# Attention: diagonal blocks over all 512 columns summed by TensorE, and the rows of negated maxima copied by VectorE in place of ScalarE

## The edit

Three things are altered together.

- The exponentials and sums of the units ("low") stop short of the diagonal: only whole units of 512 keys below the query's group, 112 to a head in place of 144. The diagonal blocks are instead computed and exponentiated over all 512 queries, and an extra set of matmuls with a matrix `lone` (zeros, and ones in the denominator's column) adds their unmasked entries from column r*128 on to the denominator. GpSimd writes the masked piece into a buffer of its own, `kept`, in place of the ring buffer.
- The three rows of negated maxima are copied by VectorE in place of ScalarE.
- `head_order` has lengths and places to match, so every engine's order is laid down anew.

```diff
@@ def low_width(u):
-    return max(0, min(KC, P * (i + 1) - KC * c))
+    return KC if c < i // TPC else 0
...
@@ def head_order():
-    kinds = {"pe": ("row", "turn", "unit", "block", "value"), "act": ("rowcopy", "low", "exp", "weight"),
-             "dve": ("negate", "zcopy", "zraw", "max", "total"),
+    kinds = {"pe": ("row", "turn", "unit", "block", "value"), "act": ("low", "exp", "weight"),
+             "dve": ("negate", "rowcopy", "zcopy", "zraw", "max", "total"),
...
         if kind == "value":
-            return 1000 if BLOCKS[x * QUAD][2] is None else 700
+            return 600 if BLOCKS[x * QUAD][2] is None else 1300
...
@@ gpsimd
                     elif kind == "mask":
-                        r = BLOCKS[x][2]
+                        g, _, r = BLOCKS[x]
                         pool.wait_ge(prob_ready, FREE + h * NBL + x + 1)
-                        blk = prob[:, x % RING, r * P:(r + 1) * P]
-                        nc.gpsimd.tensor_tensor(blk, blk, keep[:], ALU.mult).then_inc(masked, 1)
+                        if r == 0:
+                            n = TURN[g] - NKEPT
+                            wait_for(pool, valued, h if n >= 0 else h - 1, NQ, LAST_QUAD[GROUPS[n]] + 1)
+                        nc.gpsimd.tensor_tensor(kept[:, TURN[g] % NKEPT, r], prob[:, x % RING, r * P:(r + 1) * P],
+                                                keep[:], ALU.mult).then_inc(masked, 1)
@@ scalar
-                    elif kind == "rowcopy":
-                        act.wait_ge(neg_T, FREE + h * NCH + TURN[x] + 1)
-                        nc.scalar.copy(q[QK_ROWS:, b, x * CH:(x + 1) * CH],
-                                       ring_bank("row", x)[QK_ROWS:ROWS, :]).then_inc(row_ready, 1)
                     elif kind == "exp":
-                        w = block_width(x)
...
-                        nc.scalar.activation(prob[:, x % RING, 0:w], ring_bank("block", x)[:, 0:w], ACT.Exp
+                        nc.scalar.activation(prob[:, x % RING], ring_bank("block", x)[:], ACT.Exp
                                              ).then_inc(prob_ready, 1)
@@ vector
+                    elif kind == "rowcopy":
+                        dve.wait_ge(neg_T, FREE + h * NCH + TURN[x] + 1)
+                        nc.vector.tensor_copy(q[QK_ROWS:, b, x * CH:(x + 1) * CH],
+                                              ring_bank("row", x)[QK_ROWS:ROWS, :]).then_inc(row_ready, 1)
@@ tensor
-                        nc.tensor.matmul(ring_bank(kind, x)[:, 0:w], k[:, b, kb * P:(kb + 1) * P],
-                                         q[:, b, g * CH:g * CH + w], start=True, stop=True).then_inc(block_scored, 1)
+                        nc.tensor.matmul(ring_bank(kind, x)[:], k[:, b, kb * P:(kb + 1) * P],
+                                         q[:, b, g * CH:(g + 1) * CH], start=True, stop=True).then_inc(block_scored, 1)
...
                             for j, g, kb, r in quad:
                                 col = kb % TPC * VW
+                                nc.tensor.matmul(zacc[col:col + VW, r * P:CH], lone[:], prob[:, j % RING, r * P:CH],
+                                                 start=False, stop=False)
+                            for j, g, kb, r in quad:
+                                col = kb % TPC * VW
                                 if r > 0:
                                     nc.tensor.matmul(zacc[col:col + VW, 0:r * P], vh[:, b, kb, :],
                                                      prob[:, j % RING, 0:r * P], start=False, stop=False)
 
                                 last = nc.tensor.matmul(zacc[col:col + HD, r * P:(r + 1) * P], vh[:, b, kb, 0:HD],
-                                                        prob[:, j % RING, r * P:(r + 1) * P], start=False, stop=True)
+                                                        kept[:, TURN[g] % NKEPT, r], start=False, stop=True)
```

More of the change, by code:

```diff
@@ L912 @@
 NB = 2
+NKEPT = 2
 LAG = 6
@@ L1096, in bank_before @@
             return (h, u - d) if u >= d else (h - 1, u - d + NU)
-def block_width(j):
-    r = BLOCKS[j][2]
-    return CH if r is None else (r + 1) * P
 def head_order():
     HEADS, ANCHOR = 6, {"pe": ("unit", 0), "act": ("low", LOWS[0]), "dve": ("max", 0), "pool": ("split", GROUPS[0])}
-    kinds = {"pe": ("row", "turn", "unit", "block", "value"), "act": ("rowcopy", "low", "exp", "weight"),
-             "dve": ("negate", "zcopy", "zraw", "max", "total"),
+    kinds = {"pe": ("row", "turn", "unit", "block", "value"), "act": ("low", "exp", "weight"),
+             "dve": ("negate", "rowcopy", "zcopy", "zraw", "max", "total"),
              "pool": ("split", "mask", "lift", "part", "zout", "vnext")}
@@ L1132, in long @@
         if kind == "low":
-            return 236 + 0.833 * low_width(x)
+            return 236 + 0.833 * KC
         if kind in ("block", "exp"):
-            return 20 + 0.41 * block_width(x) if kind == "block" else 66 + 0.833 * block_width(x)
+            return 20 + 0.41 * CH if kind == "block" else 66 + 0.833 * CH
         if kind == "value":
-            return 1000 if BLOCKS[x * QUAD][2] is None else 700
+            return 600 if BLOCKS[x * QUAD][2] is None else 1300
         return length[kind]
@@ L1166, in needs @@
         if kind == "mask":
-            return [at("exp", h, x)]
+            n = place[kind] // TPC - NKEPT
+            return [at("exp", h, x), at("value", n // NCH, LAST_QUAD[GROUPS[n % NCH]]) if n >= 0 else 0]
         if kind == "value":
@@ L1233, in attend @@
         keep = sb("keep", [P, P])
+        kept = sb("kept", [P, NKEPT, TPC, P])
+        lone = sb("lone", [P, VW])
         neg_c = sb("neg_c", [P, 2, NT, NKC])
@@ L1343, in _ @@
                 for tile, value in ((vh[:], 0.0), (k[QK_ROWS:, :, :], 1.0), (zeros[:], 0.0), (neg3[:], 0.0),
-                                    (sums_c[:], 0.0), (neg_c[:], 0.0)):
+                                    (sums_c[:], 0.0), (neg_c[:], 0.0), (lone[:], 0.0)):
                     own.done(nc.gpsimd.memset(tile, value))
@@ L1348, in _ @@
                                                  fill=0.0, base=0, channel_multiplier=1))
+                own.done(nc.gpsimd.memset(lone[:, HD:HD + 1], 1.0))
                 nc.gpsimd.memset(vh[:, :, :, HD:HD + 1], 1.0).then_inc(const_ready, 1)
@@ L1409, in run @@
                         i, c = UNITS[x]
-                        w = low_width(x)
                         if x == LOWS[0]:
@@ L1413, in run @@
                         act.wait_ge(unit_max, FREE + h * NU + x + 1)
-                        ps = S[S_BANK[x]][:, 0:w]
+                        ps = S[S_BANK[x]][:]
                         nc.scalar.activation(ps, ps, ACT.Exp, bias=neg_c[:, b, i, c:c + 1],
```

## What the kernel has to compute

```python
qk = jnp.einsum('bhqd,bhkd->bhqk', q, k)
qk = qk / jnp.float32(np.sqrt(s))
p = jax.nn.softmax(qk, axis=-1)
mask = jnp.triu(jnp.ones((s, s), dtype=p.dtype), k=0)
p = p * mask
z = jnp.einsum('bhqk,bhkd->bhqd', p, v)
```

## Where the time went without the edit

| | before |
|---|---|
| median of 3 runs | 5207.48 us (5204.07 to 5210.32) |
| profiled execution, its own time | 5205.8 us |
| its span | 5204.1 us |
| TensorE busy | 4501.3 us, 86% |
| VectorE busy | 4360.4 us, 84% |
| ScalarE busy | 3719.8 us, 71% |
| GpSimd busy | 1500.3 us, 29% |
| mean granted TensorE clock | 0.956 of full speed |

### Profiler output for the unedited kernel

One profiled execution on the slowest core, in us unless ns is written; L12 is line 12 of the kernel. 1 busy time (PEld: TensorE's weight loads), 2 busy tenths in 40 slices (PEclk: granted clock), 3 DMA queues, 4 the chain that ended last, 5 costly groups with the idle time before them and its releaser, 6 DMA issues. The chain is left out here.

```text
span 5204.1 us, 85002 instructions
## 1 busy us (share of the span) xinstructions
PE 4501.3 (86%) x21170; PEld 2136.1 (41%) x21170; DVE 4360.4 (84%) x7543; ACT 3719.8 (71%) x8794; POOL 1500.3 (29%) x2053
## 2 busy tenths in 40 slices
PE   6888888778778999899898998998989998399998
PEld 2333333335653233333333333333333332288887
DVE  5999999966556999999999999999999997466654
ACT  4555555522433999999999999999999998344443
POOL 3676666633001011111111111111111111444432
PEclk8999999999888899999999999999999999699999
DMA  3444444420004011011101110111001100312111
GB/s 123 132 132 129 132 131 131 134 81 21 7 13 109 1 15 16 2 15 15 16 1 16 15 16 2 16 15 16 10 8 15 15 3 1 92 56 70 56 63 52
DMA packets 201607, 246.26 MB, mean 47 GB/s; under 512 B 82979, under 2 KB 112550, under 8 KB 197686
## 3 DMA queue, kind: packets, MB, share of 16 engines
q1 hardware_dynamic: 198118, 234.55, 17.6%
q10 hardware_dynamic: 3024, 6.34, 0.4%
HBM read 219.07 MB, written 21.76 MB: 46 GB/s over the span
## 5 line engine op out<-in xcount | busy, mean ns | idle before, releaser
L1445 DVE TENSOR_REDUCE a_neg_c<-a_S 128x1 f32<-128x512 f32 x4096 | 2505.6, 681 | 86.1 <-PE a_S L1491 81.3
L1415 ACT ACTIVATE a_S<-a_S,a_neg_c 128x512 f32<-128x512 f32 (+3 forms) x2304 | 1565.4, 690 | 75.8 <-DVE a_neg_c L1445 67.3
L1491 PE MATMUL a_S<-a_k,a_q 96*128 96x512 bf16 x4096 | 1268.1, 390 | 231.6 <-ACT a_S L1415 176.4
L1429 ACT ACTIVATE a_prob<-a_B 128x512 f32<-128x512 f32 (+3 forms) x2304 | 1349.6, 630 | 55.9 <-PE a_B L1505 51.3
L1505 PE MATMUL a_B<-a_q,a_k 99*128 99x512 bf16 (+3 forms) x2304 | 798.3, 364 | 55.5 <-ACT a_prob L1429 21.0
L1491 PEld LDWEIGHTS a_S<-a_k,a_q 96*128 96x128 bf16 x4096 | 345.6, 99 | 1101.0 <-ACT a_S L1415 930.6
L1377 POOL TENSOR_TENSOR a_prob<-a_prob,a_keep 128x128 f32<-128x128 f32 x512 | 228.6, 454 | 1863.2 <-ACT a_prob L1429 1858.8
L400 DVE TENSOR_TENSOR_SCAN m_h<-m_dA,m_h_end,m_dBx 128x512 f32<-128x512 f32 x512 | 625.2, 1262 | 31.3 <-PE m_Y L499 18.1
L1415 ACT ACTIVATION_READ_ACCUMULATOR a_S<-a_S,a_neg_c 128x1 f32 x2304 | 626.1, 272 | 1.4
L253 POOL TENSOR_TENSOR m_h<-m_h,m_crep 128x1024 f32<-128x1024 f32 x256 | 602.4, 2353 | 37.8 <-POOL m_h_end L249 1.9
L499 PE MATMUL m_Y<-m_h,ident 128*128 128x512 f32 x1024 | 504.5, 627 | 101.0 <-POOL m_h L253 100.9
(11 more groups left out here) (323 smaller groups left out, 6073.4 us busy)
## 6 DMA issues: line engine op xcount, KB each, us to landing
m_brep<-bc_states SPq DMA_DIRECT2D x256, 256.0 KB, 3.2
m_crep<-bc_states SPq DMA_DIRECT2D x256, 256.0 KB, 3.2
x_cw<-expert_weights SPq DMA_DIRECT2D x128, 256.0 KB, 3.2
parts<-p_parts SPq DMA_DIRECT2D x48, 256.0 KB, 2.5
a_q<-parts SPq DMA_DIRECT2D x96, 128.0 KB, 6.1
a_k<-parts SPq DMA_DIRECT2D x96, 128.0 KB, 6.6
X<-in_L_attn_x SPq DMA_DIRECT2D x4, 1024.0 KB, 11.0
tail_x<-in_x_tiles SPq DMA_DIRECT2D x8, 512.0 KB, 3.8
```

Source lines behind the costliest of these rows:

```text
L1415: nc.scalar.activation(ps, ps, ACT.Exp, bias=neg_c[:, b, i, c:c + 1], accum_out=sums_c[:, b, i, c:c + 1]).then_inc(low_summed, 1)
L1429: nc.scalar.activation(prob[:, x % RING, 0:w], ring_bank("block", x)[:, 0:w], ACT.Exp).then_inc(prob_ready, 1)
L1445: nc.vector.tensor_reduce(neg_c[:, b, i, c:c + 1], S[S_BANK[x]][:], AX.X, ALU.max, negate=True).then_inc(unit_max, 1)
L1491: nc.tensor.matmul(S[S_BANK[x]][:], q[0:QK_ROWS, b, i * P:(i + 1) * P], k[0:QK_ROWS, b, c * KC:(c + 1) * KC], start=True, stop=True).then_ ...
```

## Expected

VectorE and ScalarE were taken to share the attention's bound, leaving VectorE: 168.5 us busy plus 3.5 idle makes 172 us a head, 1.1 more, times 16 is +18 us: 5225 us, range 5175 to 5285 us.

## On the chip

The kernel now needs 1.1% more time.

The changed kernel takes 5266.6 us (median of 4 runs, 5263.18 to 5268.39), the kernel before 5208.65 us beside it. The ratio is 1.011, with a 95% interval of 1.0098 to 1.0123: 58 us slower.

What follows compares the result with a forecast made beforehand.

Steps and rivals of the forecast that it cites:

- VectorE would be the bound, and ScalarE would stop being one: Attention: VectorE's work becomes 168.5 us a head; ScalarE loses a net 13 to 18 us and stops being a bound.
- ScalarE's terms: Attention, a head: 32 exponentials fewer, 16 to 18 us; 8 copies fewer, 4.6 us; wider blocks add at most 8 us.
- The price of a copy: Negated-maxima copies on VectorE: 0.6 us each, 4.9 us a head, from the maxima's 0.612 and the accumulator copy's 0.684 us.
- the forecast of the total: VectorE's busy time in the attention becomes 168.5 us a head, from 163.6, by gaining the 8 copies.
- the idle time: VectorE's idle time in the attention falls from 7.3 to 3.5 us a head, new waits for the row products included.
- the case for a faster kernel: ScalarE starved VectorE: idle 1 us, head 169.5 us, kernel about 5185 us; chance of faster by over 0.2%: 0.30.
- TensorE was put too high: TensorE in the attention reaches about 162 us a head from 154.3, still below VectorE but with less slack.
- The extra pass: TensorE's one more pass of the diagonal quads: 0.5 us net for each of 8 quads, 4 us a head.
- The wider blocks: TensorE gains 8 x 768 score columns a head: 12 x 0.38 = 4.6 us at most.

## Afterwards

### Why the prediction was right in direction and too low in size

The changed kernel is 58 us slower; the forecast was 5225 us, 18 more than before. The main cause of the 58 us is the eight copies a head (the rows of negated maxima) that moved to VectorE, the engine whose queue bounds the attention. With the copies put back on ScalarE and the rest of the change kept, the kernel took 5203.0 us, 64 us less; with the copies alone moved in the kernel before, it took 5294.08 us, 83 us more. The diagonal part alone (wider blocks, fewer sums, the extra matmuls) is worth 6 us, the other way. Busy times and idle times below are us a head, from the 2400 us in the middle of the attention; 16 heads make the kernel's.

**That VectorE would be the bound, and ScalarE would stop being one, was right.** The forecast put VectorE at 168.5 us of work a head and let ScalarE lose 13 to 18 us. Measured were 168.4 us, and 14.3 us less on ScalarE (164.4 to 150.1). ScalarE's terms were off both ways: 16 to 18 us for the 32 sums, where leaving them out of the kernel before took 13.4 us from it (164.4 to 151.0), and up to 8 us more for the wider blocks, where the diagonal part alone ended only 4.1 us above that (155.1).

**The price of a copy was too low.** The forecast took 0.6 us a copy, from the maxima and from the copy of the accumulator. The timeline of VectorE in the changed kernel shows how the new copy is dearer (start, length, operation):

```profile
2542.81 0.69 DVE L1441 TENSOR_REDUCE a_neg_c<-a_S 128x1 f32<-128x512 f32 x1 [1.52 <-PE a_S L1491]
2543.53 0.70 DVE L1455 CAST a_q<-a_B 3x512 bf16<-3x512 f32 x1
2544.26 3.08 DVE L1441 TENSOR_REDUCE a_neg_c<-a_S 128x1 f32<-128x512 f32 x5
2547.37 0.70 DVE L1455 CAST a_q<-a_B 3x512 bf16<-3x512 f32 x1
2548.10 1.29 DVE L1441 TENSOR_REDUCE a_neg_c<-a_S 128x1 f32<-128x512 f32 x2
2549.30 0.68 DVE L1452 COPY a_zT<-a_zacc 128x512 f32<-128x512 f32 x1
2549.90 1.28 DVE L1441 TENSOR_REDUCE a_neg_c<-a_S 128x1 f32<-128x512 f32 x2
```

From one maximum to the next over a CAST pass 1.45 us (2542.81 to 2544.26). Two maxima follow each other at 0.61, so the copy costs 0.84 us. The COPY of the accumulator begins 0.09 us before the maxima ahead of it have ended and costs 0.60 us; the CAST begins 0.03 us after the instruction ahead has ended, and the next begins 0.03 us after it. Eight copies are 6.7 us a head, not 4.9. Of these the gaps of 0.03 us count as idle, 0.5 us a head; the rest, 6.2 us, is busy time. The two pairs of kernels that differ in the place of the copies (and so in their order) bear it out: VectorE was busy 6.2 us a head more in the changed kernel (162.2 to 168.4) and 5.7 more in the kernel before (163.4 to 169.1). That the forecast of the total was met to 0.1 us is luck: the diagonal part took 1.2 us from VectorE's busy time, which the forecast didn't have. A maximum lasted 681 ns in both kernels, but took 0.608 us of the queue in place of 0.612 (2198.5/3617 and 2208.1/3608): 1.1 us a head from more overlap. That this comes from fewer waits for scores (69 in 2400 us, before 191) is likely, not shown.

**The step that failed most is the idle time.** The forecast let VectorE's idle time fall by 3.8 us a head (7.3 to 3.5), because ScalarE got out of the way; it fell by 1.6 (6.9 to 5.3). VectorE's busy time grew as forecast, so the head grew by 3.4 us (170.3 to 173.7) and not by 1.1: 16 x 2.3 = 37 of the 42 us that the forecast was too low. Idle time was not mostly ScalarE's: the kernel before without its sums on the diagonal, with 13.4 us a head less for ScalarE and an order of its own, kept 6.1 of the 6.9 us. Nearly half of what is left comes once every two heads, where the loop turns: 3.01 us in one piece and 1.52 us shortly after, 2.3 us a head.

```profile
2536.82 0.69 DVE L1441 TENSOR_REDUCE a_neg_c<-a_S 128x1 f32<-128x512 f32 x1 [3.01 <-PE a_S L1491]
```

Relieving ScalarE doesn't take that stop away. At the same turn VectorE waited 2.21 us in the kernel before, and 2.88 us in that kernel without the sums on the diagonal, with ScalarE relieved:

```profile
2518.70 0.69 DVE L1445 TENSOR_REDUCE a_neg_c<-a_S 128x1 f32<-128x512 f32 x1 [2.21 <-PE a_S L1491]
```

```profile
2514.70 0.69 DVE L1445 TENSOR_REDUCE a_neg_c<-a_S 128x1 f32<-128x512 f32 x1 [2.88 <-PE a_S L1491]
```

The second, shorter wait does differ between the kernels. Even the best kernel of the set, with the copies on ScalarE and less work for TensorE, kept 4.9 us. For the same reason the case for a faster kernel, idle time down to 1 us a head and 5185 us, wasn't near.

**The worth of taking work from ScalarE was small, and the extra pass of TensorE took most of it.** With the copies on ScalarE the diagonal part without its extra matmuls (and so without that part of the denominator) took 5160.84 us, 52 us under the kernel before beside it, and with them 5203.0. The matmuls make the last product of a group later, and VectorE, with its fixed order, stands before the copy of the accumulator: 40.6 us in the 2400 us, against 14.6 without them. With the copies on VectorE the same matmuls cost 6 us, within the intervals of both runs, and that wait isn't there. In the changed kernel VectorE comes to the accumulator late enough: here the last product ends at 2548.85, and the copy begins at 2549.30 (above).

```profile
2548.24 0.61 PE L1536 MATMUL a_zacc<-a_kept,a_vh 128*16 128x128 f32 x4
```

All 111 copies of the 2400 us begin 0.16 to 0.49 us after that end (median 0.37); without the extra matmuls, in the same order, the median is 1.03. So the two parts don't add up: -6 and +83 would make 77, and together they cost 58.

**TensorE was put too high**: 162 us forecast, 157.4 measured. The extra pass was put at 4 us; it added 2.6 us in the changed kernel (154.8 to 157.4) and 3.4 with the copies on ScalarE (151.9 to 155.3). The wider blocks were put at up to 4.6 us; the changed kernel without the extra pass was only 1.1 above the kernel before (153.7 to 154.8), in another order.

**What stays open**: how much of each difference belongs to the order of the instructions. The changed kernel with two assumed lengths set back, the work being the same, took 5357.1 us, 90 us more, with the idle time of VectorE at 10.0 us a head. Each kernel here has an order of its own, except that leaving out the extra matmuls changes no order: those two pairs compare like with like. Elsewhere differences of 2 us a head in idle time may be that of the order. That the copies cost VectorE time is above this doubt, since it shows as busy time, in both pairs. Open too is TensorE's part in the two slowest kernels: with the copies alone moved, and with the two lengths set back, it was busy 2.2 and 3.0 us a head more for the same work, at a mean granted clock of 0.948 in place of 0.956. Whether that lengthened the kernels or only followed from their waits, no run here separates.

### What to carry to other kernels

Where two engines are both busy over 95%, work moved from one to the other is paid for by the receiver, most of it in the kernel's time (here 5.7 us more busy time made the head 5.2 us longer in one pair, 6.2 us made it 3.8 longer in the other), and what the giver gains counts only so far as the receiver's idle time came from it: find out what that idle time is made of (here a loop's turn, and products that end late) before crediting it. Price an operation by the distance between its neighbours' starts in the timeline, as its own duration hides whether it overlaps them. In a kernel whose order comes from a list of assumed lengths, lengths that don't fit can cost more than the change of the work: here 90 us against 58.

### What the runs showed of the hardware

**A copy that doesn't overlap.** The copy of three rows from partition 96 to partition 96 (f32 in PSUM to bf16) took 0.697 us, hardly longer than the 0.677 us of a copy of 128 rows, and overlapped neither of its neighbours: 0.84 us of the queue against 0.60. The Trainium skill, in "VectorE: DVE Perf Modes", section "Two Vector instructions with no wait between them", says that an instruction is held until all earlier ones of the engine have finished where an input or its output starts in another group of 32 partitions than the last instruction's in that memory. The trace agrees: the maxima and the accumulator's copy begin at partition 0 and overlap by 0.08 to 0.09 us, the CAST begins at 96 and neither it nor its follower overlaps. No run here moved the rows to other partitions or changed their number, so the cause is read, not tested. The change of type is not enough for it: in the stage before the attention a CAST from f32 to bf16 that begins at partition 0 (SBUF to SBUF) starts 0.09 us before the instruction ahead of it has ended (1604.77 and 1.23 make 1606.00).

```profile
1604.77 1.23 DVE L1012 TENSOR_TENSOR p_parts<-p_full,p_parts 128x1024 bf16<-128x1024 f32 x1
1605.91 0.69 DVE L1009 CAST p_parts<-p_full 128x1024 bf16<-128x1024 f32 x1
```

**The turn of the loop.** The loop's body holds two heads. At its turn TensorE stands still; the timeline of the changed kernel (TensorE), and windows around it:

```profile
2532.12 1.06 PE L1516 MATMUL a_zacc<-a_prob,a_vh 128*32 128x512 f32 x8
2536.18 1.03 PE L1491 MATMUL a_S<-a_k,a_q 96*128 96x512 bf16 x2 [2.99 <-issue]
2537.00 0.64 PE L1504 MATMUL a_B<-a_q,a_k 99*128 99x512 bf16 x1
```

```profile
2533.00:2536.20 3.20, 0.21 (x5) 0.03 (x1) 0.82 (x2) 1.63 (x5) 0.00 (x0) 0.81 0.05 13
2536.20:2542.00 5.80, 5.80 (x19) 1.74 (x19) 4.46 (x9) 3.79 (x10) 1.87 (x6) 0.51 0.02 4
2542.00:2548.00 6.00, 5.07 (x41) 2.17 (x37) 5.10 (x8) 5.08 (x14) 2.79 (x8) 1.00 0.02 4
```

TensorE idles 2.99 us for no other engine ("issue"), and the granted clock is 0.51 in the 5.8 us after it, the lower of its two levels (1.2 GHz): a block's matmul takes 0.64 us in place of 0.38. From 2542 us the clock is 1.00 again; at 2542.81 VectorE ends a wait of 1.52 us more. The kernel before has the same turn, with a wait of 2.21 us on VectorE. On the stop itself the Trainium skill, in "Runtime: NRT & Kernel Launch", section "Instruction fetch mechanics", says that instructions are prefetched in sequence and that a branch out of the loaded pages waits for a fetch; the trace has the wait and its place. From 2530 to 2540 us it also shows 7 packets of the two queues that carry instructions, from 2560 to 2570 us one; for which engine they were, and that TensorE waited for them, no run here shows.

```profile
q8 instruction: 3, 0.05, 2.3%
q14 instruction: 4, 0.03, 1.1%
```
